# Edge groups that belong to the block of their middle edge, with one extra tile per block boundary

**Profile.** The page is one execution under the profiler, slowest core; times in us unless marked ns, Lnnn a source line. Parts: engine busy times, 40 slices in busy tenths (PEclk is TensorE's granted clock), DMA queues, the critical chain, the costliest instruction groups (busy, mean ns, idle before and its releaser), DMA issues. The chain is left out here.

```text
span 3299.6 us, 35879 instructions
## 1 busy us (share of the span) xinstructions
PE 2894.1 (88%) x8017; PEld 1240.3 (38%) x8017; DVE 2112.1 (64%) x3348; ACT 1847.6 (56%) x4926; POOL 1404.2 (43%) x1542
## 2 busy tenths in 40 slices
PE   3989887799998799999889999869999999996998
PEld 1333333233334333333333333434355554443443
DVE  7888873788985489888388898463555512225142
ACT  4666643899994799997589999423222311111001
POOL 5777760677772377775077777100111100002010
PEclk9999998999999899999999999989899979998995
DMA  6777760777772477775177777210101010000000
GB/s 200 210 210 211 210 174 23 224 207 206 210 210 79 161 205 210 210 207 166 38 241 204 211 210 208 84 45 0 29 16 21 11 65 26 25 25 29 6 22 10
DMA packets 153379, 417.41 MB, mean 127 GB/s; under 512 B 37975, under 2 KB 46634, under 8 KB 152879
## 3 DMA queue, kind: packets, MB, share of 16 engines
q0 software_dynamic: 109632, 358.78, 37.7%
q1 hardware_dynamic: 42210, 53.84, 5.2%
q10 hardware_dynamic: 1338, 2.62, 0.2%
HBM read 393.77 MB, written 16.75 MB: 124 GB/s over the span
## 5 line engine op out<-in xcount | busy, mean ns | idle before, releaser
L696 POOL DMA_INDIRECT gathered_rows<-node_table,src_i x1368 | 1295.3, 947 | 736.3 <-DMA node_table<-xe 305.1
L962 PE MATMUL sum_ps<-gathered_rows,one_hot_dst 128*128 128x512 f32 x2736 | 1334.4, 608 | 100.2 <-PE sum_ps L962 36.9
L725 DVE SCALAR_TENSOR_TENSOR gathered_rows<-we_ps,weight_neg,gathered_rows 128x512 f32<-128x512 f32 x1368 | 975.4, 746 | 170.7 <-DMA gathered_rows<-node_table,src_i 113.3
L962 PEld LDWEIGHTS sum_ps<-gathered_rows,one_hot_dst 128*128 128x128 f32 x2736 | 485.6, 190 | 607.2 <-issue 533.9
L870 ACT ACTIVATE hT<-iota_src_odd,pair_src_neg 128x1251 bf16<-128x1251 int16 x360 | 478.4, 1329 | 89.8 <-PE mm_ps L1070 89.3
L885 ACT ACTIVATE dst_distance<-iota_dst,dst_neg 128x128 f32<-128x128 f32 x1368 | 527.9, 386 | 0.0
L737 DVE TENSOR_TENSOR agg<-sum_ps,agg 125x512 f32 x684 | 468.3, 685 | 76.7 <-PEq L965 71.7
L893 ACT ACTIVATE one_hot_dst<-dst_distance 128x128 f32<-128x128 f32 x1368 | 406.1, 297 | 146.8 <-PE sum_ps L962 140.4
L1070 PE MATMUL mm_ps<-hT 128*128 128x417 bf16 x1080 | 250.6, 340 | 80.1 <-PE sum_ps L962 19.9
L1070 PEld LDWEIGHTS mm_ps<-hT 128*128 128x128 bf16 x1080 | 81.0, 96 | 399.2 <-issue 161.2
L1766 DVE SCALAR_TENSOR_TENSOR x_nodes<-out_ps,gate,x_nodes 125x512 f32<-125x512 f32 x80 | 60.1, 751 | 211.8 <-PE out_ps L1676 211.8
(11 more groups left out here) (316 smaller groups left out, 2593.0 us busy)
## 6 DMA issues: line engine op xcount, KB each, us to landing
gathered_rows<-node_table,src_i POOLq DMA_INDIRECT x1368, 3.7
node_table<-xe SPq DMA_DIRECT2D x40, 256.0 KB, 2.0
gine_w<-in_L_gnn_W SPq DMA_DIRECT2D x8, 1024.0 KB, 14.3
moe_w<-in_L_ffn_W SPq DMA_DIRECT2D x16, 512.0 KB, 4.4
pair_sums<-sums_of_pairs SPq DMA_DIRECT2D x1, 3127.5 KB, 10.8
pair_sums_in<-pair_sums SPq DMA_DIRECT2D x1, 3127.5 KB, 12.0
q_and_peak<-qT SPq DMA_DIRECT2D x8, 312.5 KB, 3.3
k_and_one<-kT SPq DMA_DIRECT2D x8, 312.5 KB, 4.4
```

The source lines that it names most:

```text
L696: gp.indirect_dma_start(out=rowsb[:, s, :], out_offset=None, in_=k.node_table[:, :], in_offset=bass.IndirectOffsetOnAxis(ap=k.src_i[:, t:t ...
L725: vec.scalar_tensor_tensor(rowsb[:, s, :], we_ps[:], k.weight_neg[:, t:t + 1], rowsb[:, s, :], ALU.mult, ALU.max).then_inc(mixed, 1)
L962: pe.matmul(sum_ps[g % BANKS][:], hot[:, s, :], rowsb[:, s, :], start=(j == 0), stop=(j == TG - 1)).then_inc(slot_free, 1)
```

**Timings so far.**

- time, median of three: 3298.26 us
- profiled execution: time, span: 3301.52 us, 3299.6 us
- busy in the span: TensorE, VectorE, ScalarE, GpSimd: 2894.1, 2112.1, 1847.6, 1404.2 us
- mean granted clock of TensorE: 0.955 of full speed
- edge loops, first gather to last add: layer 0, layer 1: 46 to 489 us, 588 to 1029 us
- end of the edge loop of layer 3: 2088 us

**Task.**

```python
for l in range(4):
    e = edge_weight1 @ We[l] + be[l]
    m = relu(x[src] + e)                                  # one row per edge
    agg = segment_sum(m, dst, num_segments=1250)
    h = ((1 + eps[l]) * x + agg) @ W1[l] + b1[l]
    h = relu(batch_norm(h) * gamma[l] + beta[l])
    x = relu(h @ W2[l] + b2[l])
```

**Patch.** Groups are assigned by rounding a block's first edge to the nearest group instead of up, so a group works for the block of its middle edge. Then the edges of the other block all lie in one of the group's two tiles, and one extra tile holds them, in a group of its own: it gathers the first or the second tile, for the block before or after, which `f_second` says. These nine groups no longer stand at the end but after every 16th group. The tile without edges is left out, so a layer has 332 tiles in 171 groups, ten of them of one tile. The tables of the edges are made for this in the stage before the layers; the sums of the weights are split at group 150 instead of at the end of the main groups, and pair counts are spread over 167 groups instead of 171.

```diff
+FIX_EVERY = 16
+def group_order():
+    groups = []
+    for g in range(G0):
+        groups.append((g, [t for t in range(g * TG, (g + 1) * TG) if t < TM]))
+        r, left = divmod(g + 1, FIX_EVERY)
+        if left == 0 and r < NB:
+            groups.append((G0 + r - 1, [T0 + r - 1]))
+    return groups
+ORDER = group_order()
+GROUP_AT = [g for g, _ in ORDER]
+COLUMN = [t for _, tiles in ORDER for t in tiles]
+GROUP_OF = [n for n, (_, tiles) in enumerate(ORDER) for _ in tiles]
+FIRST = [GROUP_OF.index(n) for n in range(NG)]
+T = len(COLUMN)
+END = FIRST[1:] + [T]
...
-                    ch.mark(vec.tensor_scalar(group_i[:, i, :], start[:], 1.0 / ge, 0.5 - 0.5 / ge, ALU.mult, ALU.add))
+                    inside = P - 1 if i == 0 else 0
+                    ch.mark(vec.tensor_scalar(group_i[:, i, :], start[:], 1.0 / ge, 0.5 - (inside + 0.5) / ge,
+                                              ALU.mult, ALU.add))
...
+                ch.step(vec.scalar_tensor_tensor(f_second[:], f_floor[:, 2:3], -float(TG), f_floor[:, 0:1],
+                                                 ALU.mult, ALU.add))
...
-    PAIR_AT = [i * NG // GPL for i in range(GPL)]
+    PAIR_AT = [i * (NG - 4) // GPL for i in range(GPL)]
...
-                            in_offset=bass.IndirectOffsetOnAxis(ap=k.src_i[:, t:t + 1], axis=0),
+                            in_offset=bass.IndirectOffsetOnAxis(ap=k.src_i[:, COLUMN[t]:COLUMN[t] + 1], axis=0),
...
-                            for t in range(g * TG, (g + 1) * TG):
+                            for t in range(FIRST[g], END[g]):
                                 tile(l, t)
...
-                    for j in range(TG):
-                        t = g * TG + j
+                    for t in range(FIRST[g], END[g]):
                         s = t % SLOTS
                         pe.wait_ge(hot_set, l * T + t + 1)
                         pe.wait_ge(mixed, l * T + t + 1)
-                        pe.matmul(sum_ps[g % BANKS][:], hot[:, s, :], rowsb[:, s, :], start=(j == 0),
-                                  stop=(j == TG - 1)).then_inc(slot_free, 1)
-                    pe.wait_ge(slot_free, l * T + (g + 1) * TG)
+                        pe.matmul(sum_ps[g % BANKS][:], hot[:, s, :], rowsb[:, s, :], start=(t == FIRST[g]),
+                                  stop=(t + 1 == END[g])).then_inc(slot_free, 1)
+                    pe.wait_ge(slot_free, l * T + END[g])
                     pe.sem_inc(group_summed, 1)
```

More of the change, by code:

```diff
@@ L25 @@
 GROUPS = (TG, TPG)
+FIX_TILES = (1, TPG)
 T0 = -(-E // (P * TPG)) * TPG
@@ L31 @@
 NG = G0 + NB - 1
-T = NG * TG
+TM = -(-E // P)
+NT = T0 + NB - 1
 NPG = T0 // TPG + NB - 1
@@ L159, in edge_tables @@
         from_on = k.sbuf("from_on", [P, 2, NB + 1], F32, c)
-        FIX = [(NB - 1) * n for n in GROUPS]
+        FIX = [(NB - 1) * n for n in FIX_TILES]
         FW = max(FIX)
@@ L167, in edge_tables @@
         f_both = k.sbuf("fix_start_and_block", [FW, 4], F32, c)
-        f_floor_i = k.sbuf("fix_floor_i", [FW, 2], I32, c)
-        f_floor = k.sbuf("fix_floor", [FW, 2], F32, c)
+        f_floor_i = k.sbuf("fix_floor_i", [FW, 3], I32, c)
+        f_floor = k.sbuf("fix_floor", [FW, 3], F32, c)
+        f_second = k.sbuf("fix_in_second", [FW, 1], F32, c)
+        s_floor_i = k.sbuf("start_floor_i", [1, 2, NB - 1], I32, c)
+        s_floor = k.sbuf("start_floor", [1, 2, NB - 1], F32, c)
         f_row = k.sbuf("fix_row", [FW, 2], F32, c)
@@ L273, in _ @@
                                     allow_small_or_imprecise_dtypes=True))
-                ch.step(gp.iota(k.block_d[0:1, G0:NG], [[D, NB - 1]], base=D, channel_multiplier=0))
                 ch.step(gp.iota(k.block_n[0:1, T0 // TPG:NPG], [[NW, NB - 1]], base=NW, channel_multiplier=0))
                 ch.step(gp.memset(one_of[:], 1.0))
-                for i, n in enumerate(GROUPS):
+                for i, n in enumerate(FIX_TILES):
                     ch.step(gp.affine_select(out=one_of[:, i, :], in_=one_of[:, i, :], compare_op=ALU.is_ge, fill=0.0,
@@ L282, in _ @@
                 ch.step(gp.memset(k.fix_in[:], 0.0))
-                ch.step(gp.affine_select(out=k.fix_in[:], in_=k.fix_in[:], compare_op=ALU.not_equal, fill=1.0,
-                                         base=1, pattern=[[-1, NB]], channel_multiplier=1))
+                for at, of in ((0, -1.0), (1, 1.0)):
+                    ch.step(gp.affine_select(out=k.fix_in[:], in_=k.fix_in[:], compare_op=ALU.not_equal, fill=of,
+                                             base=at, pattern=[[-1, NB]], channel_multiplier=1))
                 gp.sem_inc(consts, 100 - ch.done)
@@ L390, in _ @@
                 a0, a1 = FIX
-                for out, at, wide, scale in ((k.src_i[:, T0:T], 0, a0, 1.0), (k.dst_neg[:, T0:T], a0, a0, -1.0),
-                                             (k.weight_neg[:, T0:T], 2 * a0, a0, -1.0),
+                for out, at, wide, scale in ((k.src_i[:, T0:NT], 0, a0, 1.0), (k.dst_neg[:, T0:NT], a0, a0, -1.0),
+                                             (k.weight_neg[:, T0:NT], 2 * a0, a0, -1.0),
                                              (k.pair_src_neg[:, T0:T0 + a1], 3 * a0, a1, -2.0),
@@ L458, in _ @@
                     ge = n * P
-                    ch.mark(vec.tensor_scalar(group_i[:, i, :], start[:], 1.0 / ge, 0.5 - 0.5 / ge, ALU.mult, ALU.add))
+                    inside = P - 1 if i == 0 else 0
+                    ch.mark(vec.tensor_scalar(group_i[:, i, :], start[:], 1.0 / ge, 0.5 - (inside + 0.5) / ge,
+                                              ALU.mult, ALU.add))
                 ch.wait()
                 ch.step(vec.tensor_copy(group_f[:], group_i[:]))
+                ch.step(vec.memset(group_f[:, 0, NB:NB + 1], FAR))
                 for i, n in enumerate(GROUPS):
@@ L471, in _ @@
                 ch.step(vec.tensor_reduce(f_both[:], chosen[:], AX.X, ALU.add))
-                for i, n in enumerate(GROUPS):
+                for i, of, n in ((0, 0, 1), (1, 1, TPG), (2, 0, TG)):
                     ge = n * P
-                    ch.mark(vec.tensor_scalar(f_floor_i[:, i:i + 1], f_both[:, i:i + 1], 1.0 / ge, 0.5 / ge - 0.5,
+                    ch.mark(vec.tensor_scalar(f_floor_i[:, i:i + 1], f_both[:, of:of + 1], 1.0 / ge, 0.5 / ge - 0.5,
                                               ALU.mult, ALU.add))
@@ L477, in _ @@
                 ch.step(vec.tensor_copy(f_floor[:], f_floor_i[:]))
-                ch.step(vec.scalar_tensor_tensor(f_row[:], f_floor[:], 1.0, f_both[:, 2:4], ALU.add, ALU.subtract))
-                for i, n in enumerate(GROUPS):
+                ch.step(vec.scalar_tensor_tensor(f_row[:], f_floor[:, 0:2], 1.0, f_both[:, 2:4], ALU.add, ALU.subtract))
+                for i, n in enumerate(FIX_TILES):
                     ch.mark(vec.scalar_tensor_tensor(f_row[:, i:i + 1], f_row[:, i:i + 1], float(n), row_no[:],
@@ L487, in _ @@
                 vec.sem_inc(fix_at_set, 1)
-                for i, n in enumerate(GROUPS):
-                    ch.mark(vec.scalar_tensor_tensor(f_off[:, i:i + 1], f_floor[:, i:i + 1], -float(n * P),
-                                                     f_both[:, i:i + 1], ALU.mult, ALU.add))
+                ch.mark(vec.scalar_tensor_tensor(f_off[:, 1:2], f_floor[:, 1:2], -float(TPG * P), f_both[:, 1:2],
+                                                 ALU.mult, ALU.add))
+                ch.step(vec.scalar_tensor_tensor(f_second[:], f_floor[:, 2:3], -float(TG), f_floor[:, 0:1],
+                                                 ALU.mult, ALU.add))
+                ch.mark(vec.tensor_scalar(f_off[:, 1:2], f_off[:, 1:2], 0.0, FAR, ALU.is_equal, ALU.mult))
+                ch.mark(vec.tensor_scalar(f_off[:, 0:1], f_second[:], float(NP), -float(NP), ALU.mult, ALU.add))
+                ch.mark(vec.scalar_tensor_tensor(k.fix_in[:], k.fix_in[:], f_second[0:NB - 1, :],
+                                                 k.ident[0:NB - 1, 0:NB], ALU.mult, ALU.add))
                 ch.wait()
-                ch.step(vec.tensor_scalar(f_off[:], f_off[:], 0.0, FAR, ALU.is_equal, ALU.mult))
                 ch.step(vec.scalar_tensor_tensor(f_off[:], f_both[:, 2:4], float(NP), f_off[:], ALU.mult, ALU.add))
@@ L551, in _ @@
                 vec.sem_inc(fix_set, 1)
+                for i, n in enumerate((1, TG)):
+                    ch.mark(vec.tensor_scalar(s_floor_i[:, i, :], start[0:1, 1:NB], 1.0 / (n * P), 0.5 / (n * P) - 0.5,
+                                              ALU.mult, ALU.add))
+                ch.wait()
+                ch.step(vec.tensor_copy(s_floor[:], s_floor_i[:]))
+                ch.step(vec.scalar_tensor_tensor(s_floor[:, 0, :], s_floor[:, 1, :], -float(TG), s_floor[:, 0, :],
+                                                 ALU.mult, ALU.add))
+                ch.step(vec.tensor_tensor(s_floor[:, 0, :], s_floor[:, 0, :], block_no[0:1, :], ALU.add))
+                ch.mark(vec.tensor_scalar(k.block_d[0:1, G0:NG], s_floor[:, 0, :], float(D), -float(D),
```

(68 more changed lines are left out.)

**Effect.** The kernel now needs 1.1% less time.

The changed kernel takes 3265.35 us (median of four runs, 3258.01 to 3266.90) against 3298.66 us before: a ratio of 0.9894, 95% interval 0.9877 to 0.9911. That is 33 us less; 43 us were forecast, within a range that holds the measured time.

A forecast was written before the change was run, and what follows sets the result against it. GpSimd's gather issue was taken to set the pace of the edge loops: 3298.3 - 50 (forty gathers) + 1 (edge tables) + 6 (pair-loop stalls) = about 3255 us, range 3246 to 3269, faster 0.94.

The forecast's parts named there:

- The gather issue as the pace: Edge loops: GpSimd's gather issue sets the pace, about 1.25 us a tile; ten gathers fewer in four loops save 50 us.
- TensorE, 90% busy in a pair loop, was taken not to bind: Loop with pair counts: TensorE, busy 198.62 of 220 us, counted as less busy than GpSimd's gather issue; about 91% after.
- The 2 us of stalls allowed for each pair loop: Three pair loops: ScalarE rises from 94% to about 96% and single-tile groups bunch its sign passes; 6 us added in all.
- The other way to "faster" that was priced: Pair loops: ScalarE holds them, each saves ten times two one-hot passes, about 7 us; about 3266 us; no chance of its own.
- The stage before the loops, put at 1 us more: Edge tables before the layers: about six tiny VectorE steps more, some 1 us given back.
- The way to "slower" that was priced: 40 single-tile groups: VectorE's add waits for TensorE, slots run out; 1.5 us each, 60 us, 3309 us; slower 0.03.

**Why the prediction was right on the direction and 10 us too low.**

**Main cause: in the three loops with pair counts TensorE had been setting the pace, so each of the ten tiles left out saved TensorE's share and not a gather's.** In these pair loops 120 of the 171 groups have a pair tile, three more matmuls that count pairs, in 30 steps of four such groups in a row. With two of the three left out for three of every four pair tiles, the changed kernel took 3242.2 us instead of 3265.4 and its first two pair loops 422.0 and 423.8 us instead of 434.2 and 435.1; the kernel before took 3286.4 us with the same cut, instead of 3300.4. The change was then worth 44 us instead of 33.

The gather issue as the pace, 40 tiles at 1.25 us = 50 us. This is the term that was mis-sized: the loops saved 35.3 us together. It held in layer 0, which counts no pairs: 442.4 to 429.1 us, 13.3 us for ten gathers. In the other three loops it did not: they went from about 442 to 434 or 435 us and saved 7.6, 7.0 and 7.4 us. From the first pair matmul of one step to that of the next, six groups take 14.95 us with twelve tiles and 14.06 us with eleven, so a tile is worth 0.89 us. Ten of them are 8.9 us; TensorE's waits ahead of pair matmuls rise by 1.0 to 2.4 us a loop (13.3 to 14.3 us in layer 1), which fits that 13 instead of 9 steps are now five groups long. That leaves 6.5 to 7.9 us, close to what was measured. The 43.5 us by which the profiled executions differ look like the 43 us forecast by luck: 9.7 us of them arose behind the loops, at a granted clock of 0.92 instead of 0.91.

How the rows were misread. TensorE, 90% busy in a pair loop, was taken not to bind, because GpSimd is never idle for long there and issues a gather every 1.25 us. But TensorE works in order: in the groups with a pair tile it needs 2.56 us back to back where two gathers need 2.50 us, and in the others it waits 0.30 us for its own matmuls to end before it hands the bank over. Those waits belong to its pace though they count as idle. So the two are nearly tied, and an engine that is never idle for long need not be the one that sets the pace. The trace of before had shown it: where the gather issue is the pace, the engines behind it wait for what it brings. The waits for gathered rows in the kernel before, in total us, times and the longest, in 100 to 400 us (layer 0) and in 620 to 920 us (layer 1):

```profile
DVE gathered_rows L725 <- DMA gathered_rows<-node_table,src_i: 55.5, 110, 2.3
...
PE sum_ps L962 <- DVE gathered_rows L725: 11.2, 14, 1.7
```

```profile
PE sum_ps L962 <- DVE gathered_rows L725: 0.8, 2, 0.5
```

In the second stretch VectorE, which takes each gathered tile first, does not wait for a gather at all. GpSimd's own idle time is a weaker sign: 95.1 us before 301 gathers in layer 1, 0.316 us each where 0.30 us is the least, and 0.33 us after the change. Over the whole loop of layer 0, where a gather was worth its full price, it was 0.317 us too, for a few long waits at the start.

The 2 us of stalls allowed for each pair loop. From the first gather's start to the last one's it took 430.2 us in layer 1 before, and 422.8 us after: 7.4 us less and not the 12.5 us of ten gathers, so GpSimd spent 5.1 us more waiting. Of the 9.1 us that it then waited above the least, 6.2 us stand before three late gathers (the last section), but VectorE waited for none of the three, so that idle time was not added to the loop.

The other way to "faster" that was priced: ScalarE, 94% busy, holds the pair loops, each saves about 7 us, and the time is 3266 us. Its figure came true and its engine was wrong: with ScalarE's work in a pair loop cut by 36.9 us the loop stayed at 434.2 us, and the time was 3262.4 us against 3265.4 us. The Trainium skill, "Perfetto Trace Analysis", section "Identifying the Most-Contended Engine", takes the engine with the highest occupancy for the most contended one, and warns that TensorE's matmul busy share does not tell how near it is to its limit. The first half would name ScalarE here (395.25 of 434 us), and the run with its work cut decides against it; the warning agrees with the trace, where TensorE at 382.85 of 434 us, 88%, held the loop.

The stage before the loops, put at 1 us more: the first gather started at 46.8 instead of 46.4 us, 0.4 us.

The way to "slower" that was priced, 1.5 us lost at each of the 40 groups of one tile: it did not happen. Six groups with one of them are 0.89 us shorter than six without, and five groups 0.8 us on average (12.28 against 13.1 us; one such step in three gained nothing).

The change also spread the pair steps over 167 groups instead of 171. Spreading them over all 171 again gave 3270.5 us and pair loops of 434.8 to 435.6 us. So that part of the change is not where the gain went.

**What to carry to other kernels.**

An engine's share of busy time does not tell whether it sets the pace: put the time of its whole turn, with the waits its own order forces on it, beside the turn of the engine taken for the limit (here 2.56 against 2.50 us). Look whether the engines behind an issuing engine wait for what it brings: VectorE waited 55.5 us for gathers in 300 us of layer 0, and not once in 300 us of a pair loop. Where they don't wait, work taken from the issuing engine is worth only what it takes as well from the engine that does set the pace. Price a saving stage by stage: the same ten tiles were worth 13 us in one loop and 7 us in another.

**What the runs showed of the hardware that was not expected.**

Every 103rd gather comes late after a wait. Counted from 0 over the whole program, gathers 422, 525, 628, 731, 834, 937, 1040, 1143 and 1246 start 3.30 us after the matmul that frees their slot (from the records of both engines), where the others do so after 0.79 us at the least. This was seen at the same counts before and after, though the layers have ten gathers fewer; only gather 1040 started later than that before, 4.16 us behind its slot, and 319 (after) and 1349 (before) belong to the same row. The timeline of GpSimd in the kernel after, at gather 525:

```profile
818.83 0.95 POOL L742 DMA_INDIRECT gathered_rows<-node_table,src_i  x1 [0.31 <-issue]
820.08 0.95 POOL L742 DMA_INDIRECT gathered_rows<-node_table,src_i  x1 [0.30 <-PE sum_ps L1009]
823.27 0.94 POOL L742 DMA_INDIRECT gathered_rows<-node_table,src_i  x1 [2.24 <-issue]
```

When slots are free longer ahead than 3.30 us, nothing is seen: from slot to gather the median is above 7 us in layer 0, and with TensorE's pair work cut it was 4.6 to 5.0 us in the pair loops and six of the nine gaps were gone. What causes them was not tried. In the pair loops of the kernel after they cost nothing: from 22 us into each of the three loops VectorE no longer waits for a gather by more than 0.1 us, so the tiles behind a late one were still there in time.

TensorE's clock fell within a loop in the run with its pair work cut: early in the loop of layer 3 it waited 3.10 us for VectorE and then ran at half the clock, at a granted clock of 0.50, which is 1.2 GHz. The timeline, and the busy time by stretch with the granted clock third from the end:

```profile
1622.18 1.23 PE L1118 MATMUL mm_ps<-hT 128*128 128x417 bf16 x3 [3.10 <-DVE sums_of_pairs L796]
...
1623.20 3.62 PE L1009 MATMUL sum_ps<-gathered_rows,one_hot_dst 128*128 128x512 f32 x4
```

```profile
1622.00:1628.00 6.00, 5.67 (x9) 2.25 (x10) 4.31 (x8) 4.52 (x14) 3.68 (x5) 0.50 0.70 191
1628.00:1640.00 12.00, 10.77 (x27) 3.98 (x26) 10.03 (x16) 9.48 (x24) 8.58 (x10) 0.99 0.63 186
```

Four matmuls took 3.62 us instead of 1.88. At the same place of layer 1 the same wait of 3.10 us left the clock at 1.00 (600 to 612 us), and that loop took 422.0 us where this one took 429.7. So the wait alone does not decide it, and how much of the 7.7 us the fall explains stays open.
